# Row sums ahead of the masks, column steps on GpSimd, a one-hot placing of the last slot tile, and constants in another order

**Trace summary.** One profiled execution on the slowest core, in us unless ns is written; L12 is line 12 of the kernel. 1 busy time (PEld: TensorE's weight loads), 2 busy tenths in 40 slices (PEclk: granted clock), 3 DMA queues, 4 the chain that ended last, 5 costly groups with the idle time before them and its releaser, 6 DMA issues.

```text
span 1403.8 us, 20956 instructions; the slowest of 8 cores (1393.9 to 1403.8 us)
## 1 busy us (share of the span) xinstructions
PE 1221.2 (87%) x6065; PEld 502.5 (36%) x6065; DVE 629.2 (45%) x1377; ACT 739.5 (53%) x1257; POOL 385.9 (27%) x440
## 2 busy tenths in 40 slices
PE   3999999999978877899959977899888669999994
PEld 1333333333322222444424432334333334444442
DVE  0434334343565675640000426889987776000131
ACT  3578887776766766434300313667676644431110
POOL 4000000000061334310072323546566540263010
PEclk8999999999998997899979998999999879999998
DMA  9510000007053534870076794502317454284020
GB/s 154 103 16 15 16 16 1 1 1 120 1 150 83 138 103 117 157 186 16 0 122 118 142 232 85 111 16 61 91 71 152 139 118 124 75 152 88 1 90 30
DMA packets 44013, 119.91 MB, mean 85 GB/s; under 512 B 20481, under 2 KB 20865, under 8 KB 38144
## 3 DMA queue, kind: packets, MB, share of 16 engines
q0 software_dynamic: 16272, 78.65, 29.2%
q1 hardware_dynamic: 27632, 39.92, 9.2%
HBM read 137.43 MB, written 31.46 MB: 120 GB/s over the span
## 4 chain that ended last, share of the span: by engine, by line
PE 64%; DVE 11%; issue 10%; ACT 6%; DMA 4%; POOL 3%; SPq 1%; DVEq 0%; ACTq 0%; POOLq 0%
PE SL L1206 11%; PE CX L433 8%; PE SL L1212 8%; PE P L393 5%; PE SL L409 5%; PE P L1212 4%; PE CX L1212 4%; PE P L387 3%; PE P L511 3%; PE SL L1536 3%; PE P L1206 2%; PE CX L1206 2%; DVE XS L758 2%; PE CX L511 1%; DMA CB<-cbits 1%
## 5 line engine op out<-in xcount | busy, mean ns | idle before, releaser
L1206 PE MATMUL SL<-XT,W 128*128 128x512 bf16 x768 | 174.0, 384 | 0.0
L639 ACT ACTIVATE PB<-SL,BSP 128x512 bf16<-128x512 f32 (+1 forms) x240 | 133.1, 620 | 53.0 <-PE SL L409 37.5
L642 ACT ACTIVATE PB<-SL 128x1024 bf16<-128x1024 f32 x140 | 138.6, 1016 | 38.9 <-PE SL L409 37.1
L393 PE MATMUL P<-XB,WQK 128*128 128x512 bf16 x512 | 141.1, 387 | 14.1 <-DMA XB<-xT 14.1
L409 PE MATMUL SL<-QK 64*128 64x512 bf16 (+3 forms) x640 | 117.0, 361 | 29.4 <-ACT PB L639 13.7
L1212 PE MATMUL SL<-W,H 128*128 128x512 bf16 x512 | 116.3, 386 | 16.2 <-DMA W<-W2g 14.8
L1267 ACT ACTIVATE H<-SL,CP 128x512 bf16<-128x512 f32 x96 | 66.0, 688 | 100.9 <-PE SL L1206 99.9
L1347 DVE SCALAR_TENSOR_TENSOR XE<-SL,STATS,XE 128x512 f32<-128x512 f32 x16 | 11.7, 750 | 226.7 <-PE SL L1212 226.7
L1206 PEld LDWEIGHTS SL<-XT,W 128*128 128x128 bf16 x768 | 75.1, 99 | 89.4 <-issue 5.0
L433 PE MATMUL CX<-PB,VTHI 128*128 128x512 bf16 (+3 forms) x320 | 90.9, 368 | 10.4 <-DVE PB L990 6.7
L958 DVE CAST QK<-P 128x512 bf16<-128x512 f32 x64 | 44.2, 690 | 111.6 <-PE P L393 111.4
(11 more groups left out here) (225 smaller groups left out, 2074.2 us busy)
## 6 DMA issues: line engine op xcount, KB each, us to landing
W<-W1g POOLq DMA_DIRECT2D x16, 1024.0 KB, 18.6
W<-W2g POOLq DMA_DIRECT2D x16, 1024.0 KB, 10.4
XS<-x SPq DMA_DIRECT2D x16, 512.0 KB, 5.3
X<-XS SPq DMA_DIRECT2D x16, 512.0 KB, 3.0
XS<-X SPq DMA_DIRECT2D x16, 512.0 KB, 3.8
y<-XS SPq DMA_DIRECT2D x16, 512.0 KB, 3.2
WQK<-Wqkh POOLq DMA_DIRECT2D x8, 512.0 KB, 5.2
X2B<-XS POOLq DMA_DIRECT2D x16, 256.0 KB, 6.0
```

What stands on the lines that cost most here:

```text
L393: mm = e.matmul(out, k.WQK[:, w0:w0 + 128], k.XB[b][c], start=(c == 0), stop=(c == NC - 1))
L639: ac = e.activation(pb[:, i * 512 + lo:(i + 1) * 512], sl[:, i * 512 + lo:(i + 1) * 512], AF.Exp, scale=0.125, bias=k.BSP[:, b:b + 1])
L642: ac = e.activation(pb, sl, AF.Exp, scale=0.125)
L1206: mm = e.matmul(P[up_bank(l, i)], w[:, q + c * 128:q + c * 128 + 128], k.XTS[l][b][:, c * 512:c * 512 + 512], start=(c == 0), stop=(c == N ...
```

**Old kernel.**

| what | value |
|---|---|
| time, median of 3 runs | 1401.73 us (1401.38 to 1403.55) |
| profiled execution: its time, and the span of its slowest core | 1405.36 us, 1403.8 us |
| spans of the 8 cores | 1393.9 to 1403.8 us |
| TensorE busy | 1221.2 us, 87% of the span |
| ScalarE, VectorE, GpSimd busy | 739.5 us (53%), 629.2 us (45%), 385.9 us (27%) |
| share of the chain that ended last | TensorE 64%, VectorE 11%, issue 10%, ScalarE 6%, DMA 4%, GpSimd 3% |
| 380 to 420 us: TensorE, VectorE, ScalarE, GpSimd busy | 31.19, 26.57, 25.68, 21.02 us |
| 420 to 460 us: the same | 33.13, 22.21, 25.95, 9.69 us |

**Computes.**

```python
# layer 0
x = layernorm(x + attention(x, Wq, Wk, Wv) @ Wo + bo)        # 16 heads, causal, ALiBi slopes
scores = x @ w_router; top_scores, top_idx = top_k(scores, 1024)
update = sigmoid(top_scores) * (gelu(x[top_idx] @ W1 + b1) @ W2 + b2)
x = layernorm(x.at[top_idx].add(update))                     # the other 1024 rows pass through
# layer 1: time mixing, then a second routed FFN
xx = shift_by_one_token(x)
xk, xv, xr = x * mix + xx * (1 - mix)                        # one mix vector each
k, v, r = xk @ Wk.T, xv @ Wv.T, sigmoid(xr @ Wr.T)
x = layernorm(x + (r * wkv(w, u, k, v)) @ Wo.T)              # wkv: a recurrence over the tokens
x = layernorm(where(selected, ffn(x), x))
```

**Change tried.**

- At the start SyncE's queue loads the key scales, the exponential's biases and the causal triangle; the column constants, the rest of the bit constants and the attention bias follow once the third part of x is in. One semaphore (`first_in`) stands for the first three, one (`rest_in`) for the rest, which VectorE and ScalarE wait for at step 40.
- The attention bias is no longer added by GpSimd. It is split into three bf16 parts, and TensorE adds it with one more matmul of 3 rows ahead of each of the 32 halves of the output projection.
- In a step VectorE does `row_add` first, before mask, take-out, normalising and evictions. `row_moments` and `row_score` of the first 12 row tiles go from VectorE to GpSimd, ahead of each tile's normalising.
- After the layer-0 FFN the rows of the last slot tile are set to zero in X2B beforehand. The first block of XTM is read without waiting for that tile; TensorE adds the tile by a one-hot matmul to each of the 8 columns of the block (`merge`), ScalarE writes the result back to XTM, and only then is the difference formed. The tile is scattered to X2B after the first block has been read. XTM lies elsewhere, over the buffer of slot tile 4 instead of over weights of the FFN; the high halves of two weights are loaded after the scatters into X2 instead of before them; `difference` alternates between two PSUM banks instead of four in the first block.

The diff, cut to its core:

```diff
 WO_AT = [234 + 44 * kk // 16 for kk in range(16)] + [278 + 2 * kk for kk in range(8)]
-SQUARE_AT, MOMENTS_AT, SCALE_AT, SCORE_AT = 3, 4, 6, 7
+SQUARE_AT, SCALE_AT, SCORE_AT = 3, 6, 7
...
             e.wait_ge(s.wo_ev, 32 + kk - 2)
+    if l == 0 and part != 1:
+        if kk == 0:
+            e.wait_ge(s.bo_set, 1)
+        e.matmul(k.P[wo_bank(l, kk)], k.ONES[0:3, :], k.BO3[:, h * 512:h * 512 + 512], start=True, stop=False)
     for c in range(4 if part == 1 else 0, 4 if part == 0 else NC):
...
         mm = e.matmul(k.P[wo_bank(l, kk)], lhs, rhs[:, c * 1024 + h * 512:c * 1024 + h * 512 + 512],
-                      start=(c == 0), stop=(c == NC - 1))
+                      start=(l == 1 and c == 0), stop=(c == NC - 1))
     if part != 0:
...
     x = k.XS[l][b][:, h * 512:h * 512 + 512]
-    if h == 0 and l == 0:
-        e.wait_ge(s.xs_b, i + 1)
-    elif h == 0:
+    if h == 0:
         e.wait_ge(s[f"xs{b}_in"], 16 * times)
...
+    def constants():
+        e.wait_ge(s.rest_in, 64)
+        k.v(e.tensor_copy(k.ATT[:, :, 0:2], k.IDP))
+        k.v(e.memset(k.CB_, 0.0))
+        e.tensor_copy(k.IDB, k.IDN)
+        e.tensor_scalar(k.IDM, k.IDN, -1.0, None, ALU.mult).then_inc(s.idb_set, 1)
+        for q in range(2):
+            t = k.v(e.tensor_copy(k.BOP, k.BOF))
+            e.wait_ge(s.v_tick, t)
+            t = k.v(e.scalar_tensor_tensor(k.BOF, k.BOP, k.CP[0:3, 178 + q:179 + q], k.BOF, ALU.mult, ALU.add))
+            e.wait_ge(s.v_tick, t)
+        e.tensor_copy(k.BO3, k.BOF).then_inc(s.bo_set, 1)
+
     def take_out(m):
...
+    e.wait_ge(s.first_in, 48)
     tri = k.TRI.unsqueeze(1).to_broadcast([128, 2, 128])
...
     evicted = FIRST
-    e.wait_ge(s.cb_in, 16)
-    k.v(e.tensor_copy(k.ATT[:, :, 0:2], k.IDP))
-    k.v(e.memset(k.CB_, 0.0))
-    e.tensor_copy(k.IDB, k.IDN)
-    e.tensor_scalar(k.IDM, k.IDN, -1.0, None, ALU.mult).then_inc(s.idb_set, 1)
     for n, (hp, qt, kt) in enumerate(ORDER):
...
         j = kt - 4 * qt
+        for kk in halves_in(n, 1):
+            row_add(e, k, 0, kk)
         if j >= 0:
...
         evicted = FILLED[n] // 8
+        if n == STEPS:
+            constants()
         if n == LATE * STEPS:
             router_sum(e, k, 0)
-        for kk in halves_in(n, 1):
-            row_add(e, k, 0, kk)
         for i in tiles_in(n, 1):
             row_dot(e, k, 0, i)
-        for i in tiles_in(n, MOMENTS_AT):
-            row_moments(e, k, 0, i, k.v, k.s.v_tick)
-        for i in tiles_in(n, SCORE_AT):
-            row_score(e, k, 0, i, k.v, k.s.v_tick)
         for p in pairs_in(n, COMPARE_LATER):
...
-    e.wait_ge(s.wr_in, 32)
-    for i in range(8):
-        row_bias(e, k, i)
     for i in range(12):
-        if i in BIAS_BEFORE:
-            row_bias(e, k, BIAS_BEFORE[i])
+        row_moments(e, k, 0, i, k.g, s.g_tick)
+        row_score(e, k, 0, i, k.g, s.g_tick)
         tile(i)
-    row_bias(e, k, 14)
-    row_bias(e, k, 15)
     for b in (5, 6, 7):
...
         weight = k.WP
+        t = k.v(e.tensor_scalar(k.VK, k.IDF[:, 7:8], -256.0, None, ALU.add))
+        e.wait_ge(s.v_tick, t)
+        t = k.v(e.tensor_scalar(k.OH7, k.IOTA, k.VK, None, ALU.is_equal))
+        e.wait_ge(s.v_tick, t)
     else:
...
         e.wait_ge(s.y_r, 8 * l + j + 1)
+        if l == 0 and j == 7:
+            e.wait_ge(s.zs_out, 16)
+            e.tensor_scalar(k.Y7, x, k.MM[:, j:j + 1], k.RP[:, j, 0:1], ALU.subtract, ALU.mult).then_inc(s.y7_set, 1)
         e.tensor_scalar(x, x, k.MM[:, j:j + 1], k.RP[:, j, 0:1], ALU.subtract, ALU.mult).then_inc(s.yn, 1)
...
-        e.wait_ge(s.d_mm, 8)
-        load_half(e, k.VTA, k.vtd, 0, s.vtl_in)
-        load_half(e, k.RTA, k.rtd, 0, s.rtl_in)
-        load_half(e, k.VTA, k.vtd, 1, s.vth_in)
-        load_half(e, k.RTA, k.rtd, 1, s.rth_in)
+        t = k.g(e.memset(k.Y7, 0.0))
+        e.wait_ge(s.g_tick, t)
+        e.indirect_dma_start(out=k.X2B, out_offset=bass.IndirectOffsetOnAxis(ap=k.IDI[:, 7:8], axis=0),
+                             in_=k.Y7, in_offset=None).then_inc(s.zs_out, 16)
+        spread_slots(e, k)
+        return
...
-        e.wait_ge(s.yn, 8 * l + j + 1)
-        x = k.XE[l][j]
-        if l == 0:
-            to = bass.IndirectOffsetOnAxis(ap=k.IDI[:, j:j + 1], axis=0)
-            e.indirect_dma_start(out=k.X2B, out_offset=to, in_=x, in_offset=None).then_inc(s[f"so{j}_out"], 16)
-            e.indirect_dma_start(out=k.X2, out_offset=to, in_=x, in_offset=None).then_inc(s[f"sx{j}_out"], 16)
-        else:
-            to = bass.IndirectOffsetOnAxis(ap=k.IDS[:, j:j + 1], axis=0)
-            e.indirect_dma_start(out=k.out, out_offset=to, in_=x, in_offset=None, bounds_check=T - 1,
-                                 oob_is_err=False).then_inc(s[f"so{j}_out"], 16)
-        if l == 0 and j == 4:
-            for i in range(3):
-                e.wait_ge(s[f"so{i}_out"], 16)
-                e.wait_ge(s[f"sx{i}_out"], 16)
-            load_half(e, k.KTA, k.ktd, 0, s.ktl_in)
-        if l == 0 and j == 5:
-            e.wait_ge(s.so3_out, 16)
-            e.wait_ge(s.sx3_out, 16)
-            load_half(e, k.KTA, k.ktd, 1, s.kth_in)
-    if l == 0:
-        e.wait_ge(s.d_mm, 16)
-        e.memset(k.XTM[:, :, 15:16], 0.0).then_inc(s.z_set, 1)
-    else:
-        for j in range(8):
-            e.wait_ge(s[f"so{j}_out"], 32)
+        e.wait_ge(s.yn, 8 + j + 1)
+        e.indirect_dma_start(out=k.out, out_offset=bass.IndirectOffsetOnAxis(ap=k.IDS[:, j:j + 1], axis=0),
+                             in_=k.XE[1][j], in_offset=None, bounds_check=T - 1,
+                             oob_is_err=False).then_inc(s[f"so{j}_out"], 16)
+    for j in range(8):
+        e.wait_ge(s[f"so{j}_out"], 32)
+
+
+def spread_slots(e, k):
+    s = k.s
+
+    def to(j):
+        return bass.IndirectOffsetOnAxis(ap=k.IDI[:, j:j + 1], axis=0)
+
+    def low(j, src):
+        e.indirect_dma_start(out=k.X2B, out_offset=to(j), in_=src, in_offset=None).then_inc(s[f"so{j}_out"], 16)
+
+    def full(j):
+        e.indirect_dma_start(out=k.X2, out_offset=to(j), in_=k.XE[0][j],
+                             in_offset=None).then_inc(s[f"sx{j}_out" if j < 5 else "sxl_out"], 16)
+
+    e.wait_ge(s.d_mm, 8)
+    load_half(e, k.VTA, k.vtd, 0, s.vtl_in)
+    load_half(e, k.RTA, k.rtd, 0, s.rtl_in)
+    for j in range(4):
+        e.wait_ge(s.yn, j + 1)
+        low(j, k.XE[0][j])
+        full(j)
+    for i in range(3):
+        e.wait_ge(s[f"so{i}_out"], 16)
+        e.wait_ge(s[f"sx{i}_out"], 16)
+    load_half(e, k.KTA, k.ktd, 0, s.ktl_in)
+    e.wait_ge(s.yn, 5)
+    low(4, k.XE[0][4])
+    full(4)
+    e.wait_ge(s.yn, 6)
+    low(5, k.XE[0][5])
+    e.wait_ge(s.yn, 7)
+    low(6, k.XE[0][6])
+    full(5)
+    full(6)
+    e.wait_ge(s.so4_out, 16)
+    e.wait_ge(s.sx4_out, 16)
+    e.memset(k.XTM[:, :, 15:16], 0.0).then_inc(s.z_set, 1)
+    e.wait_ge(s.yn, 8)
+    full(7)
+    load_half(e, k.VTA, k.vtd, 1, s.vth_in)
+    load_half(e, k.RTA, k.rtd, 1, s.rth_in)
+    e.wait_ge(s.so3_out, 16)
+    e.wait_ge(s.sx3_out, 16)
+    load_half(e, k.KTA, k.ktd, 1, s.kth_in)
+    e.wait_ge(s.xtb0_in, 64)
+    e.wait_ge(s.xtb1_in, 64)
+    low(7, k.Y7)
+
+
+def slots_back(e, k):
+
+    s = k.s
+    for j in range(5):
+        e.wait_ge(s[f"sx{j}_out"], 16)
+    e.wait_ge(s.sxl_out, 48)
...
 def dd_bank(i):
-    if i < NC:
-        return 4 + i % 4
     return 4 + i % 2 if i < 14 else 4
...
+    def merge(c):
+        if c % 4 == 0:
+            e.wait_ge(s.xtb0_in if c < 4 else s.xtb1_in, 64)
+        if c == 0:
+            e.wait_ge(s.y7_set, 1)
+        if c >= 2:
+            e.wait_ge(s.fix_cp, c - 1)
+        out = P[6 + c % 2]
+        e.matmul(out, k.IDB, k.XTM[:, c, 16:528], start=True, stop=False)
+        e.matmul(out, k.Y7[:, 128 * c:128 * c + 128], k.OH7, start=False, stop=True).then_inc(s.fix_mm, 1)
+
     def difference(i):
         blk, c = i // NC, i % NC
-        if c % 4 == 0:
+        if blk == 0:
+            e.wait_ge(s.fix_cp, c + 1)
+        elif c % 4 == 0:
             e.wait_ge(s.xtb0_in if c < 4 else s.xtb1_in, 64 * (blk + 1))
...
             e.wait_ge(s.z_set, 1)
-        if 4 <= i < 10:
-            e.wait_ge(s.lerp_p, i - 3)
+        if 2 <= i < 10:
+            e.wait_ge(s.lerp_p, i - 1)
         elif i >= 10:
...
-    for i in range(4):
-        difference(i)
+    merge(0)
+    merge(1)
+    difference(0)
+    merge(2)
+    difference(1)
+    merge(3)
     for ws in w_low:
...
         one(3, kc)
-        if kc + 4 < NC:
-            difference(kc + 4)
+        if kc + 2 < NC:
+            difference(kc + 2)
+        if 1 <= kc < 5:
+            merge(kc + 3)
     for u in range(NU):
...
+    def merged(c):
+        e.wait_ge(s.fix_mm, c + 1)
+        e.activation(k.XTM[:, c, 16:528], P[6 + c % 2], AF.Identity).then_inc(s.fix_cp, 1)
+
+    for i in range(4):
+        merged(i)
     for i in range(NC):
         product(i)
-    for j in range(8):
-        e.wait_ge(s[f"sx{j}_out"], 16)
+        if 1 <= i < 5:
+            merged(i + 3)
+    slots_back(e, k)
```

(50 more changed lines are left out.)

**Effect.** Slower: a run takes 2.2% more time than it did.

The changed kernel is slower: the ratio to the kernel before is 1.0218 (95% interval 1.0194 to 1.0241), about 1432 us against 1402. Three of its five executions, of 1431.79, 1432.65 and 1433.75 us, were undisturbed (in the others one die ran at a lower clock), and every ratio here is formed from undisturbed executions alone. The forecast was 1384 us, 1373 to 1397.

The account below looks back on a forecast made before the run. The prediction took TensorE as what should run, held in three places by late biases, VectorE's row sums, and the transposed reads after the layer-0 FFN. 5.5 + 4.5 + 8 = 18 us; 1401.7 - 18 = 1383.7, predicted 1384 us, 1373 to 1397.

Parts of the forecast that it names:

- 5.5 at the start: Kernel start: TensorE's 6.74 us idle behind the first exponential shrinks to a 1 us wait; 5.5 us gained.
- 4.5 in late attention: Late attention: about 12 of 18.5 us of row-sum waits go, against 7.4 us for 32 bias matmuls; net 4.5 us gained.
- 8 behind the layer-0 FFN: After the layer-0 FFN, where TensorE idles 16.51 us: 10 us earlier, less 2 us for added work; 8 us gained.
- these reads start once the last tile but one is scattered, some 13 us earlier: After the layer-0 FFN: the first four transposed reads, begun at 842.04 before, start some 13 us earlier, while the FFN ends.
- less 2 us for merges and copies in turn with the two-bank differences: First block after the layer-0 FFN: merges and copies alternating with two-bank differences cost 2 us of the 10 us.
- The later blocks move along with it: Blocks after the first, behind the layer-0 FFN: they move earlier along with the first block; no separate size given.
- is full from there to the late steps: From the first exponentials to the late steps: TensorE is full, so 5.5 us are counted as gained.
- The forecast's way to the other side: Bias matmuls cost 7.4 us, mask waits replace row-sum waits, ranking ends 10 us later, weight halves hold mixing: 1413.6 us; slower 0.06.

**Why the prediction was wrong.**

It forecast 18 us of gain in three terms: 5.5 at the start, 4.5 in late attention, 8 behind the layer-0 FFN. Measured was a loss of 30 us.

**The main cause is the one-hot placing behind the layer-0 FFN.** With it undone and all else kept, the kernel took 0.9925 of the time before, so it costs 0.0293, some 41 us on the slowest core and 34.9 us by the mean of the eight cores, where 8 us of gain were forecast. It costs by two waits in a row. TensorE's gap from the FFN's end to the first work on the transposed rows grew from 18.0 to 34.8 us, and the stretch from there to ScalarE's first activation of the keys from 13.6 to 31.6 us (means of four cores). With the three weight halves loaded ahead of the scatters the first fell to 15.2 us and the kernel to 1.0033; with only TensorE's order in the columns changed the second fell to 21.6 us and the kernel to 1.0120; with both it took 0.9958.

**The step that failed first** read: "these reads start once the last tile but one is scattered, some 13 us earlier". Only the waits that the change had edited were followed. On the same queue, ahead of the reads, stands the load of a router row that waits for a memset on VectorE, and this memset comes after the last tile's normalising. So the reads still began behind the FFN's end, at 819.05 us, 4 us nearer to it than before. There they met what the change had moved: three halves of 1024 KB, issued at 819.83 to 820.94 us. The first four reads took 34.1 us instead of 7.0. With the router row's load moved behind the reads, and the halves left where they are, the reads began at 811.86 us, eight were issued in 10.76 us, TensorE waited 4.03 us, and the kernel took 0.9998.

**The second failed step** is a size: "less 2 us for merges and copies in turn with the two-bank differences". It came to 18.0 us. The costs of the added instructions were counted, not their order: TensorE waited for GpSimd's mixed input (lerp) of a column before it did the merge, the one-hot matmul of a later column, that ScalarE had to write back before it could feed GpSimd's next lerp. A column took 4.2 to 4.8 us, by the granted clock of the core; with merge and difference ahead of the wait, 2.44 us.

**The third:** "The later blocks move along with it". With SyncE's queue no longer waiting for VectorE's memset, so that the reads are free, and with the columns reordered, the first key activation came 7.4 us earlier than with the placing undone, and the kernel gained nothing on it (0.9930 against 0.9925): the second block's reads waited 25.8 us for the last tile's scatter, which had to follow the first block's reads and came behind the weight halves. So the placing, as it is laid out here, is worth nothing even with both faults out. Whether it gives a gain with the halves early and the gate free at once was not tried.

**A fourth failed step was hidden by luck.** The first two terms, 10 us together, stand against 10.5 us with the placing undone (6 to 15 by its interval), yet neither was right. For the start the forecast said that TensorE "is full from there to the late steps", so that its 5.5 us would last. They did not: the lead over the kernel before was 8.0 us until about 100 us after the start and 1.4 us from about 120 us on. The constants that had been put off held VectorE for 5.3 us at step 40, TensorE waited 5.08 us for the mask behind them, and its granted clock was 0.53 for 6 us afterwards; this rests on the traces, as no run moved the constants.

In late attention 12 us less of waits, less 7.4 us for 32 bias matmuls, were to give 4.5 us. From the first to the last matmul of the output projection TensorE took 7.0 us less. Its waits for row sums fell by 10.2 us, all its waits in the stretch by 15.0 us, the bias matmuls took some 13 us (0.41 each and not 0.23), and the granted clock was 0.94 instead of 0.92. Another 2.9 us, not forecast, came up to the end of the FFN, and what gave them was not taken apart. So the sum was met by errors that cancel: the first term was 4 us too large, the second 2.5 us too small, and 2.9 us came where none was forecast.

**What was right:** the row sums were a wait that could be taken off TensorE, and the first exponential came 6.25 us earlier, near the 5.5 us of the forecast. The forecast's way to the other side named weight halves that hold the mixing, but as weights that come late; they hurt by filling the DMA engines while the reads ran.

**What to carry to other kernels.**

When a wait is taken off a transfer, walk its queue backwards: the transfer starts no earlier than everything issued ahead of it, and a load there that waits for an unrelated engine gates it all the same. Bulk loads that are moved off one critical transfer land on the next; look for what runs in the window into which they go. The same holds for work put off on an engine: follow a gain at the start up to the stage behind it, as 6.6 of 8.0 us were lost here where the put-off constants were prepared. When work is added to a loop of several engines that wait in program order, follow one round of it through all queues before adding up durations: here an order that cost each engine little made a round of 4.2 to 4.8 us out of one of 2.44.

**What the runs showed of the hardware.**

Beside three loads of 1024 KB, a transposed read of 128x512 took up to 31.6 us from issue to landing, against 2.6 to 5.8 us in the kernel before, and held up its own queue: one was 15.0 us in issue, where the median is 1.24. The DMA engines were full in that stretch (share 1.10) while they moved only 145 GB/s; 222 GB/s were moved from 800 to 840 us in the kernel before. A scatter of 128 rows issued right behind the same loads, on their queue, took 22.5 us to land, against 2.8 us where it was issued 36 us after them. A matmul of 3 rows by 512 columns between matmuls of 128 rows was not cheaper but dearer than one of these: it started 0.31 us after the one ahead and the next started 0.32 us after it, where 128 rows follow 128 rows at 0.22 us.
